# A transformer layer on eight cores: prefix sums of the second FFN product copied between PSUM banks by ScalarE, and the first product's temporaries moved off the y buffers

## The edit

In the second FFN product the banks hold running sums. X takes A11 B11; a fourth bank V (the former transposition banks) takes S1 T1 and becomes the part `qa` shared by two blocks. ScalarE copies X to Y when the first product is there, TensorE goes on accumulating into both, ScalarE copies Y to Z, and Z, when S3 T3 has been added, to a buffer `u3t` in SBUF. VectorE evacuates five results a unit (V, X, `u3t`, Y, Z) in place of seven, and adds `qa` to two blocks in place of three at a tile's end. The weight sums of a unit come after V's evacuation, the G sums of the next unit after X's. ScalarE issues a tile's store after the copies of the unit behind the tile's last. In the first product `ts1`, `tac`, `tcc` and `gst0` lie at other places, and the waits for the y stores at its start are gone; the first G sums of the second product now wait for the last store out of `gst0` and come after the last addition to `ts1`. The last tile's second norm and its stores come some steps sooner in the engines' programs.

```diff
--- before.py
+++ after.py
@@ -107,10 +107,10 @@
 T_LN = table((t, k - 3) for t, k in enumerate(TR_KEY))
 T_YA = table((w, 4 * (NPROJ + w) + 4) for w in range(NWO))
 T_YS = table((w, 4 * (NPROJ + w) + 5) for w in range(NWO))
-T_NM2 = table((t, wq(t) + 22) for t in range(16))
-T_LN2 = table((t, wq(t) + 23) for t in range(16))
-T_YST = table((t, wq(t) + 20) for t in range(16))
-T_LST = table((t, wq(t) + 27) for t in range(16))
+T_NM2 = table((t, wq(t) + (22 if t < 15 else 18)) for t in range(16))
+T_LN2 = table((t, wq(t) + (23 if t < 15 else 19)) for t in range(16))
+T_YST = table((t, wq(t) + (20 if t < 15 else 18)) for t in range(16))
+T_LST = table((t, wq(t) + (27 if t < 15 else 20)) for t in range(16))
 T_XL = table((t, max(wq(t) - 28, 0 if t == 0 else 4 * NPROJ + 1))
              for t in range(16))
 T_LL = table((t, max(wq(t) + 34, 4 * NPROJ + 70 + 4 * t)) for t in range(8))
@@ -148,6 +148,9 @@
 F2_T1 = {(o, t): max(u for u, x in enumerate(F2U) if x[:2] == (o, t))
          for o in range(2) for t in range(8)}
 F2_ORD = {x: n for n, x in enumerate(sorted(F2_T1, key=lambda x: F2_T1[x]))}
+OUT_AT = {}
+for _x in sorted(F2_T1, key=lambda x: F2_T1[x]):
+    OUT_AT.setdefault(min(F2_T1[_x] + 1, NU2 - 1), []).append(_x)
 NW1 = 12
 
 
@@ -239,10 +242,10 @@
            for j in range(3)]
     w0s = [at("w0s0", [128, 3 * 1024], F16, 196608),
            at("w0s1", [128, 3 * 1024], F16, 57344)]
-    ts1 = at("ts1", [128, 512], F32, 63488)
-    tac = at("tac", [128, 512], F32, 65536)
-    tcc = at("tcc", [128, 512], F32, 67584)
-    gst = [at("gst0", [128, 4 * 640], F16, 69632),
+    ts1 = at("ts1", [128, 512], F32, 212992)
+    tac = at("tac", [128, 512], F32, 215040)
+    tcc = at("tcc", [128, 512], F32, 217088)
+    gst = [at("gst0", [128, 4 * 640], F16, 188416),
            at("gst1", [128, 4 * 640], F16, 202752)]
     b1t = at("b1t", [128, 1024], F32, 73728)
     aq = [at(f"aq{j}", [128, 8 * 640], F16, o)
@@ -254,6 +257,8 @@
     ebuf = [at(f"eb{j}", [128, 2048], F32, 8192 * (j - 1) if j else 112640)
             for j in range(8)]
     qa = [at(f"qa{j}", [128, 512], F32, 57344 + 2048 * j) for j in range(8)]
+
+    u3t = [at(f"u3t{j}", [128, 512], F32, 212992 + 2048 * j) for j in range(2)]
 
     idh = at("idh_s", [128, 128], F16, 210944)
     mgt = at("mgt_s", [128, 128], F16, 211200)
@@ -279,7 +284,7 @@
             "sMax", "sExp", "sNorm", "sG", "sPV", "sO", "sYe",
             "sXt", "sB0", "sW0S", "sF1P", "sF1E",
             "sF1A", "sGsum", "sGst0", "sGst1", "sAS", "sW1S", "sF2P",
-            "sF2E", "sB1L", "sFin")}
+            "sF2E", "sFork", "sB1L", "sFin")}
 
         def sems(name, n):
             return [ctx.enter_context(nc.semaphore(f"{name}{j}"))
@@ -737,7 +742,7 @@
                         ).then_inc(fs["sB1L"], 16)
 
         def store_o(s, op, t8):
-            s.wait_ge(fs["sFin"], 3 * (F2_ORD[op, t8] + 1))
+            s.wait_ge(fs["sFin"], 2 * (F2_ORD[op, t8] + 1))
             s.dma_start(
                 ov[t8 // 4, t8 % 4, :, :, op * 1024:(op + 1) * 1024],
                 ebuf[t8][:, 0:2048].rearrange("p (h o) -> p h o", h=2)
@@ -792,15 +797,20 @@
             tn.wait_ge(fs["sF1E"], 5 * u + 3)
             f1_prod(tn, u, "Y", False, w0sum(u, 2), B22, True)
 
+        def f2_bank(u, which):
+            if which == "V":
+                return ptr[u % 2][:, :].bitcast(F32)
+            return bank(u, which)
+
         def f2_prod(tn, u, which, first, lblk, bblk, last):
             op, t8, p0, nk = F2U[u]
             ins = None
             for k in range(nk):
                 ins = tn.matmul(
-                    bank(u, which), alhs(u, lblk, k),
+                    f2_bank(u, which), alhs(u, lblk, k),
                     w1blk(p0 + k, bblk),
-                    start=(first and k == 0), stop=(k == nk - 1),
-                    skip_group_check=not first)
+                    start=(first and k == 0), stop=(last and k == nk - 1),
+                    skip_group_check=True)
             ins.then_inc(fs["sF2P"], 1)
 
         def f2_unit(tn, u):
@@ -808,25 +818,37 @@
             tn.wait_ge(sA[u % 3], 16 * (u // 3 + 1))
             tn.wait_ge(fs["sW1S"], 4 * (p0 + nk))
             if u >= 2:
-                tn.wait_ge(fs["sF2E"], 7 * (u - 2) + 4)
+                tn.wait_ge(fs["sF2E"], 5 * (u - 2) + 2)
             else:
                 tn.wait_ge(fs["sF1A"], 5 * (NU1 - 2 + u) + 2)
+                tn.wait_ge(fs["sTe0"], NT0)
+                tn.wait_ge(fs["sTe1"], NT0)
             f2_prod(tn, u, "X", True, A11, B11, False)
+            f2_prod(tn, u, "V", True, S1, T1, True)
+            tn.wait_ge(fs["sAS"], 2 * (u + 1))
+            tn.wait_ge(fs["sFork"], 3 * u + 1)
+            f2_prod(tn, u, "Y", False, S2, T2, False)
+            f2_prod(tn, u, "X", False, A12, B21, True)
+            tn.wait_ge(fs["sFork"], 3 * u + 2)
+            f2_prod(tn, u, "Z", False, S3, T3, False)
+            f2_prod(tn, u, "Y", False, S4, B22, True)
+            tn.wait_ge(fs["sFork"], 3 * u + 3)
+            f2_prod(tn, u, "Z", False, A22, T4, True)
+
+        def f2_forks(sc, u):
+            n, e = 7 * u, 5 * (u - 2)
+            if u < 2:
+                sc.wait_ge(fs["sF1E"], 5 * (NU1 - 2 + u) + 5)
+            else:
+                sc.wait_ge(fs["sF2E"], e + 4)
+            sc.wait_ge(fs["sF2P"], n + 1)
+            sc.copy(f2_bank(u, "Y"), f2_bank(u, "X")).then_inc(fs["sFork"], 1)
             if u >= 2:
-                tn.wait_ge(fs["sF2E"], 7 * (u - 2) + 7)
-            else:
-                tn.wait_ge(fs["sF1E"], 5 * (NU1 - 2 + u) + 5)
-            tn.wait_ge(fs["sAS"], 2 * (u + 1))
-            f2_prod(tn, u, "Y", True, S2, T2, False)
-            f2_prod(tn, u, "Z", True, S3, T3, False)
-            tn.wait_ge(fs["sF2E"], 7 * u + 1)
-            f2_prod(tn, u, "X", False, A12, B21, True)
-            tn.wait_ge(fs["sF2E"], 7 * u + 2)
-            f2_prod(tn, u, "Y", False, S1, T1, False)
-            tn.wait_ge(fs["sF2E"], 7 * u + 3)
-            f2_prod(tn, u, "Z", False, A22, T4, True)
-            tn.wait_ge(fs["sF2E"], 7 * u + 5)
-            f2_prod(tn, u, "Y", False, S4, B22, True)
+                sc.wait_ge(fs["sF2E"], e + 5)
+            sc.wait_ge(fs["sF2P"], n + 3)
+            sc.copy(f2_bank(u, "Z"), f2_bank(u, "Y")).then_inc(fs["sFork"], 1)
+            sc.wait_ge(fs["sF2P"], n + 5)
+            sc.copy(u3t[u % 2][:], f2_bank(u, "Z")).then_inc(fs["sFork"], 1)
 
         def f1_gelu(sc, u, blk_, src, n):
             sc.activation(gblk(u, blk_),
@@ -913,42 +935,43 @@
             first, last = u == F2_T0[op, t8], u == F2_T1[op, t8]
             n = 7 * u
             q = qa[t8][:]
-            v.wait_ge(fs["sF2P"], n + 1)
+            v.wait_ge(fs["sF2P"], n + 2)
             if first:
                 if u == 0:
                     v.wait_ge(fs["sF1A"], 5 * NU1)
                 if op == 0:
                     v.wait_ge(fs["sGst0"], 16 * 32)
                 else:
-                    v.wait_ge(fs["sFin"], 3 * (F2_ORD[0, t8] + 1))
+                    v.wait_ge(fs["sFin"], 2 * (F2_ORD[0, t8] + 1))
                     v.wait_ge(sOut[t8], 16)
-                v.tensor_copy(q, bank(u, "X")).then_inc(fs["sF2E"], 1)
+                v.tensor_copy(q, f2_bank(u, "V")).then_inc(fs["sF2E"], 1)
                 v.wait_ge(fs["sB1L"], 16 * (op + 1))
             else:
+                v.tensor_add(q, q, f2_bank(u, "V")).then_inc(fs["sF2E"], 1)
                 if u == Y_NEXT[op, t8]:
                     v.wait_ge(sY[t8], 16 * (op + 1))
-                v.tensor_add(q, q, bank(u, "X")).then_inc(fs["sF2E"], 1)
-            for i, (pe, acc, bk) in enumerate((
-                    (2, C21, "Y"), (3, C22, "Z"), (4, C11, "X"),
-                    (5, C22, "Y"), (6, C21, "Z"), (7, C12, "Y"))):
-                v.wait_ge(fs["sF2P"], n + pe)
-                if i in (3, 4):
-                    v.wait_ge(fs["sF2E"], n + i)
+            for pos in W1S_MID.get(u, ()):
+                f2_wsum(v, pos)
+            for pe, acc, bk in ((4, C11, "X"), (5, C22, "U3"), (6, C12, "Y"),
+                                (7, C21, "Z")):
                 c = eacc(t8, acc)
-                if first and i in (0, 1, 2, 5):
+                if bk == "U3":
+                    v.wait_ge(fs["sFork"], 3 * u + 3)
+                    src = u3t[u % 2][:]
+                else:
+                    v.wait_ge(fs["sF2P"], n + pe)
+                    src = f2_bank(u, bk)
+                if first:
                     h = 512 * (acc % 2)
-                    v.tensor_add(c, b1t[:, h:h + 512], bank(u, bk)
+                    v.tensor_add(c, b1t[:, h:h + 512], src
                                  ).then_inc(fs["sF2E"], 1)
                 else:
-                    v.tensor_add(c, c, bank(u, bk)).then_inc(fs["sF2E"], 1)
-                if i == 2:
-                    for pos in W1S_MID.get(u, ()):
-                        f2_wsum(v, pos)
-                if i == 4 and u + 1 < NU2:
```

(26 more changed lines are left out.)

## The computation

```python
# x: 2 x 8192 x 2048, f32
x = x + attn(layernorm(x), Wq, Wk, Wv, Wo)      # 16 heads, rope, window of 512
x = x + ffn(layernorm(x), W0, bias0, W1, bias1)

def ffn(x, W0, bias0, W1, bias1):
    X = x.reshape(-1, H).astype(float16)
    D = dot(X.astype(float32), W0.T) + bias0     # 2048 -> 8192
    D = gelu(D, approximate=False).astype(float16)
    E = dot(D.astype(float32), W1.T) + bias1     # 8192 -> 2048
    return E.astype(float16).reshape(B, L, H)
```

## The kernel as it stood

| | before |
|---|---|
| median of 3 runs | 2868.64 us (2867.15 to 2892.67) |
| the profiled execution | 2884.17 us, span 2882.6 us (core 6, the slowest) |
| spans of the eight cores | 2846.2 to 2882.6 us |
| TensorE matmuls (PE), busy | 2780.0 us, 96% of the span |
| VectorE (DVE), busy | 1748.6 us, 61% |
| ScalarE (ACT), busy | 691.8 us, 24% |
| mean granted TensorE clock, core 6 | 0.983 of full speed |

### One profiled run, no edit

One profiled execution on the slowest core, in us unless ns is written; L12 is line 12 of the kernel. 1 busy time (PEld: TensorE's weight loads), 2 busy tenths in 40 slices (PEclk: granted clock), 3 DMA queues, 4 the chain that ended last, 5 costly groups with the idle time before them and its releaser, 6 DMA issues.

```text
span 2882.6 us, 45244 instructions; the slowest of 8 cores (2846.2 to 2882.6 us)
## 1 busy us (share of the span) xinstructions
PE 2780.0 (96%) x15424; PEld 1435.6 (50%) x15424; DVE 1748.6 (61%) x3405; ACT 691.8 (24%) x1286; POOL 154.9 (5%) x273
## 2 busy tenths in 40 slices
PE   4999999999999999989999999999999999999998
PEld 3566666666566654434444444444444444434443
DVE  5656666666666674455565555555566567765566
ACT  5633333333333332222222222222100000000000
POOL 1110000000000000000000000000000000000000
PEclk9889999999999999999999999999999999999999
DMA  8472525335253788888766666776657768876564
GB/s 232 134 113 56 90 47 89 61 72 90 45 91 71 134 210 233 249 213 178 162 140 141 140 142 141 156 164 147 163 150 191 175 157 213 218 177 171 146 179 157
DMA packets 280180, 420.71 MB, mean 146 GB/s; under 512 B 182420, under 2 KB 223380, under 8 KB 258964
## 3 DMA queue, kind: packets, MB, share of 16 engines
q0 software_dynamic: 40528, 177.23, 32.3%
q1 hardware_dynamic: 235076, 223.81, 28.7%
q10 hardware_dynamic: 4352, 16.78, 1.6%
HBM read 417.74 MB, written 92.27 MB: 177 GB/s over the span
## 4 chain that ended last, share of the span: by engine, by line
PE 86%; DMA 6%; DVE 4%; issue 3%; ACT 1%; DVEq 0%; ACTq 0%; POOL 0%; SPq 0%; POOLq 0%
PE pk L760 26%; PE pk L799 24%; PE pk L352 14%; PE pk L344 8%; PE pk L376 8%; DMA pt<-pb 3%; PE pk L427 2%; PE pk L399 1%; DMA xb<-x_ctx 1%; DMA y_sp<-yb 1%; DMA w1s<-w_l 1%; DVE sm L568 1%; DVE eb L943 1%; PE ptr L319 1%; PE pk L402 1%
## 5 line engine op out<-in xcount | busy, mean ns | idle before, releaser
L799 PE MATMUL pk<-w1s,aq 128*128 128x512 f16 x2560 | 582.5, 382 | 5.6 <-DVE eb L940 5.0
L760 PE MATMUL pk<-xop,w0r 128*128 128x512 f16 x2048 | 475.4, 380 | 10.1 <-ACT ts L1136 10.1
L799 PEld LDWEIGHTS pk<-w1s,aq 128*128 128x128 f16 x2560 | 251.8, 98 | 313.7 <-issue 16.9
L943 DVE TENSOR_TENSOR eb<-eb,pk 128x512 f32<-128x512 f32 x368 | 250.3, 686 | 197.5 <-PE pk L799 197.0
L760 PE MATMUL pk<-xop,w0s 128*128 128x512 f16 x1536 | 364.0, 380 | 0.0
L760 PEld LDWEIGHTS pk<-xop,w0r 128*128 128x128 f16 x2048 | 200.5, 98 | 253.2 <-issue 12.7
L488 ACT ACTIVATE pb<-pk,sm 128x512 f16<-128x512 f32 x256 | 175.9, 687 | 458.1 <-DVE sm L568 458.1
L799 PE MATMUL pk<-w1s,as 128*128 128x512 f16 x1024 | 248.2, 383 | 30.2 <-DVE eb L943 30.2
L760 PEld LDWEIGHTS pk<-xop,w0s 128*128 128x128 f16 x1536 | 150.6, 98 | 182.6 <-issue 2.5
L376 PE MATMUL pk<-wo,oT 128*128 128x512 f16 x1024 | 223.9, 379 | 0.0
L568 DVE TENSOR_REDUCE sm<-pk 128x1 f32<-128x512 f32 x256 | 177.2, 692 | 26.7 <-DVE pk L563 0.5
(11 more groups left out here) (92 smaller groups left out, 2958.9 us busy)
## 6 DMA issues: line engine op xcount, KB each, us to landing
w0r<-w_l POOLq DMA_DIRECT2D x64, 1024.0 KB, 14.6
aq<-g_sp SPq DMA_DIRECT2D x40, 1280.0 KB, 7.6
g_sp<-gst SPq DMA_DIRECT2D x64, 640.0 KB, 5.3
w1s<-w_l POOLq DMA_DIRECT2D x64, 512.0 KB, 10.3
aq<-g_sp SPq DMA_DIRECT2D x32, 960.0 KB, 6.6
xb<-x_ctx POOLq DMA_DIRECT2D x17, 1024.0 KB, 6.2
yb<-x_ctx SPq DMA_DIRECT2D x16, 1024.0 KB, 7.3
y_sp<-yb SPq DMA_DIRECT2D x16, 1024.0 KB, 10.5
```

Of the source, the lines that this page charges most:

```text
L760: ins = tn.matmul(bank(u, which), lhs[:, k, :], xblk(tp, rhs_blk)[:, k * 512:(k + 1) * 512], start=(first and k == 0), stop=(k == 7), skip ...
L799: ins = tn.matmul(bank(u, which), alhs(u, lblk, k), w1blk(p0 + k, bblk), start=(first and k == 0), stop=(k == nk - 1), skip_group_check=no ...
L943: v.tensor_add(c, c, bank(u, bk)).then_inc(fs["sF2E"], 1)
```

## Expected

TensorE, 96% busy, was taken as the bound. Nearly all of 45 us of waits, 6 us of clock and 0.7 us at the end made about 52 us; less 5 us for copies, net 47 us: 2822 us, range 2803 to 2844 us.

## On the chip

Change in run time: -1.1%.

The changed kernel took 2848.75 us (median of 18 runs), the kernel before, beside it, 2868.43 us. In a second measurement, on one chip beside the kernel before and one of the experiments' kernels, the same kernel had 0.9856 (0.9825 to 0.9887). The slowest core gained 1.1 to 1.4%.

The account below looks back on a forecast made before the run.

Parts of the forecast that it names:

- The idle time of the second product: Second FFN product: TensorE's waits of 5.0 us at its start and 30.2 us inside it were nearly all to go.
- The 5.0 us behind the bias load: Start of the second FFN product: the bias load holds VectorE's evacuations, TensorE waits 5.0 us; nearly all was to go.
- The clock lost behind stalls: Second product: 11 us of longer matmuls, mostly clock lost behind stalls; 6 us of it and of both starts' counted returned.
- ScalarE's copies: Second product: 216 new copies, each under 1.33 us, mostly hide; 5 us loss for exposed ones and weight-load waits.
- The first product's start: Start of the first FFN product: TensorE's 10.1 us wait, ScalarE's first copies waiting for y stores, was nearly all to go.

## Afterwards

### Why the prediction was right in direction and too large in size

The forecast was 2822 us, 47 us less than before, with a range of 2803 to 2844 us. The measured ratio of 0.9887 makes some 2836 us, a gain of 32 us: inside the range, 14 us above the forecast. The forecast is about what a core without a later loss got: a typical core gained 43 us (from 2854.7 to 2811.6 us, medians over the compared runs on one chip). The slowest core, whose time counts, got less.

- **The idle time of the second product** (forecast: the 35 us of waits for evacuated banks at its start and inside it go away): right inside it, not everywhere at its start. On the core that was fastest after the change, TensorE's idle time in that product went from 34.4 to 2.9 us. With the old scheme each of three banks had to be emptied by VectorE before its next product of the same unit; with running sums and a fourth bank, VectorE has at least nine products of time (the forecast said two units, which would be fourteen). Five evacuations a unit instead of seven also took VectorE's busy time there from 526 to 428 us. The 5.0 us behind the bias load came back on three of eight cores as waits of 7.1, 5.1 and 2.1 us (under 1 us on two more): VectorE, which waits for the bias, now holds up the next unit's G sums. With the bias load issued early no core had such a wait.
- **The clock lost behind stalls** (forecast: 6 us returned, over both products): right in kind, mis-sized. In the second product alone 14.0 us came back on that core: the same 3584 matmuls had TensorE busy for 788.9 us before, at a mean granted clock of 0.98, and for 774.9 us after, at 1.00.
- **ScalarE's copies** (forecast: they hide in most places; 5 us set aside for those that don't and for weight loads): right, and they took none of the 5 us. A copy from bank to bank took 570 ns, within one product of 1.33 us (six matmuls of 221 ns), and no wait of TensorE on one is listed on any core. The Trainium skill's page "PSUM — Partial Sum Buffer", Specifications (TRN2), says that ScalarE and VectorE can access PSUM in parallel at full bandwidth as long as they don't meet in a bank. The trace agrees: VectorE's additions out of PSUM took 687 ns on average in the kernel with the copies, 686 ns before. Waits of 2.9 to 19.3 us a core remain, for the sums of the G blocks.
- **The first product's start** (forecast: TensorE's 10.1 us of waiting for the stores of y goes away, as a plain saving): this is the step that failed. On cores without a stall the product did shrink, from 783 to 787 us on seven of eight cores before to 774.6 to 775.9 us on five of six (780.4 us on the sixth). But the removed waits had also held back what follows. Without them SyncE reaches the transposing loads of the second half of the tokens some 6 us sooner (20.6 us after the product's first matmul on one core, 26.5 us before). On some cores the two loads of one tile then hold SyncE for 35 to 52 us (on one core those of two tiles, 22 and 26 us), and the next G store, queued behind them, goes out up to 40 us late; ScalarE can't reuse its G buffer, and TensorE stands still for 17 to 34 us. Every core has to escape this for the time to fall, since the slowest one is the time. With the moved buffers, the removed waits and the sooner last norm alone, and the second product as before, the kernel took 1.003 times the time of before (0.9992 to 1.0068), with three cores of eight stalled. With the whole change and only those loads issued four units later, every core's first product took 774.6 to 774.9 us, and the kernel 0.9842 times the time of before (0.982 to 0.9864), 2820 us.

So the main cause of the measured gain is the second product: some 31 us of idle time and 14 us of clock on an undisturbed core. With its running sums alone, and the first product as before, a typical core fell from 2853.0 to 2818.5 us. Two losses keep part of the gain from the slowest core. The one that runs tie to the change is the transposing loads ahead of the G stores in SyncE's order, let in too early by the part of the change at the first product: with these loads issued later, no core at a mean clock of 0.99 or more spanned over 2819.3 us in the compared runs, against up to 2847.6 us with them left where they were. Where there was neither this loss nor the second, the unaltered change took 2817 to 2820 us (three compared runs).

The second loss is of another kind, and it set the time more often. In 8 of 14 compared runs of the first measurement two neighbouring cores had a mean clock under 0.99, and in all eight the slowest core was one of them: the median of these runs is 2850.2 us, of the six others 2831.9 us. In the profiled one this was a granted clock of 0.81 for 170 us at the second product's start, 382 matmuls in 100 us instead of 465. That it belongs to the change is not shown: the profiled run of the kernel before had it on two cores too (mean granted clock 0.90 over the first 300 us), a run with the second product's part alone had it before the changed code is reached, and in three compared runs of the whole change on another chip it was absent. That it does not belong to the change is not shown either: none of the 20 compared runs of the kernel before on the chips of the experiments had such a pair. What sets it off stays open: in the profiled execution it came right after TensorE had stood still for 7.1 and 5.1 us on these two cores, but two others that stood still for 18.9 and 24.3 us at the first product's start were at a granted clock of 1.00 again within 20 us. Why the loads are slow on some cores and not on others is open too. In the first 12 us of the hold the DMA engines of the two stalled cores were busy for only 0.24 and 0.40 of the time, at 50 and 48 GB/s; on one of them they then moved 29 GB/s in a stretch of 12 us in which they were busy all the time. The Trainium skill's page "DMA: Bandwidth & Descriptors", Issuing engines are not separate DMA queues, says that transfers issued by different engines run on the same 16 DMA engines and interleave; weight loads that GpSimd issues were under way beside the slow loads, but no run here took them away, and the low busy share at the start of the hold speaks against full engines as the whole cause.

### What to carry to other kernels

Let an engine that is idle copy a running sum to the next bank, rather than have the busy one empty every bank within a product's time: here the copies, 0.57 us each under a product of 1.33 us, cost TensorE nothing. Before a wait is taken out as a pure saving, look at what it spaces: the DMAs that start sooner, and what is queued behind them on the issuing engine, on every core. A store that frees a buffer should not stand behind a long load in one engine's order.

### What the hardware showed that was not expected

- One transposing load held its issuing engine for between 1.2 and 33.8 us on the same core in the same trace; on other cores of the same execution none took over 13.9 us (21.2 us on one).
- Taking 31.5 us of short idle times out of an 823 us stretch shortened the busy time of the same 3584 matmuls by a further 14.0 us (mean granted clock 0.98 to 1.00).
- Two neighbouring cores, not the whole die, can sit at a granted clock of 0.81 with TensorE busy all the time, for 170 us, and return to 1.00.
